# A two-layer graph attention kernel: the place of one bank copy among the exponentials, and the order of side work in turns 1, 2 and the last full turn

## The diff under test

In turns 3 to 31 ScalarE copies v0,0 after the exponentials of heads 0 and 1 instead of after those of heads 0 to 3. On TensorE, parts 0 of `attend` wait for the transposed copy of head 4 instead of head 5. In turn 2 ScalarE interleaves the transposed copies, the high parts of qk0,2 and qk0,3, the exponentials and the high parts of the attended values differently, and VectorE's low parts and inversions follow; in turn 1 VectorE makes the low part of h0 after the last scores. `norm0_apply` and `make_mask0` change places with low parts in turn 2, and in turn 31 job out1 comes after qk1 on TensorE and VectorE. Nothing is computed that was not computed before, and nothing is left out.

```diff
--- before.py
+++ after.py
@@ -634,29 +634,34 @@
                 S = STEPS * n
                 exps(S, 0)
                 exps(S, 1)
-                exps(S, 2)
-                exps(S, 3)
                 if n == 2:
+                    exps(S, 2)
+                    copy_turned(S - 1, 0)
                     job(n, ("qk0", 2))
-                    for h in range(4):
+                    for h in range(1, HEADS):
                         copy_turned(S - 1, h)
+                    job(n, ("qk0", 3))
+                    exps(S, 3)
                     exps(S, 4)
-                    copy_turned(S - 1, 4)
-                    copy_turned(S - 1, 5)
+                    attended_high(n, 1)
                     exps(S, 5)
+                    attended_high(n, 2)
+                    job(n, ("turn0", 0))
                 else:
                     job(n, ("v0", 0))
+                    exps(S, 2)
+                    exps(S, 3)
                     exps(S, 4)
                     exps(S, 5)
                     for h in range(HEADS):
                         copy_turned(S - 1, h)
                     job(n, ("qk0", 1))
                     job(n, ("qk0", 2))
-                job(n, ("qk0", 3))
+                    job(n, ("qk0", 3))
+                    job(n, ("turn0", 0))
+                    for part in range(PARTS):
+                        attended_high(n, part)
                 S = STEPS * n + 1
-                job(n, ("turn0", 0))
-                for part in range(PARTS):
-                    attended_high(n, part)
                 exps(S, 0)
                 exps(S, 1)
                 exps(S, 2)
@@ -665,7 +670,7 @@
                 job(n, ("v1", 0))
                 exps(S, 5)
                 for h in range(HEADS):
-                    if h == 4:
+                    if h == (3 if n == 2 else 4):
                         job(n, ("turn1", 0))
                     copy_turned(S - 1, h)
                 if n == 2:
@@ -942,10 +947,10 @@
             attended_low(1, 2)
             take_scores(3, (0, 1, 2))
             invert(3, 0)
-            h0_low(1)
             take_scores(3, (3, 4))
             invert(3, 1)
             take_scores(3, (5,))
+            h0_low(1)
             job(1, ("out0", 0))
             norm1_moments(1)
             invert(3, 2)
@@ -974,17 +979,25 @@
                 norm0_x_moments(n + 2)
                 norm0_x(n + 2)
                 norm0_relu(n + 2)
-                invert(S, 3)
-                invert(S, 4)
-                invert(S, 5)
-                if n > 2:
+                if n == 2:
+                    job(n, ("qk0", 3))
+                    job(n, ("turn0", 0))
+                    invert(S, 3)
+                    invert(S, 4)
+                    attended_low(n, 1)
+                    invert(S, 5)
+                    attended_low(n, 2)
+                else:
+                    invert(S, 3)
+                    invert(S, 4)
+                    invert(S, 5)
                     job(n, ("qk0", 1))
                     job(n, ("qk0", 2))
-                job(n, ("qk0", 3))
-                job(n, ("turn0", 0))
+                    job(n, ("qk0", 3))
+                    job(n, ("turn0", 0))
+                    for part in range(PARTS):
+                        attended_low(n, part)
                 S = STEPS * n + 1
-                for part in range(PARTS):
-                    attended_low(n, part)
                 take_scores(S, (0, 1, 2, 3))
                 invert(S, 0)
                 take_scores(S, (4, 5))
@@ -998,15 +1011,21 @@
                 h0_low(n)
                 invert(S, 5)
                 job(n, ("turn1", 0))
-                norm0_apply(n + 2)
-                make_mask0(n + 1)
                 if n == 2:
                     job(n, ("qk0", 0))
-                job(n, ("out1", 0))
+                norm0_apply(n + 2)
+                if n > 2:
+                    make_mask0(n + 1)
+                if n < G - 1:
+                    job(n, ("out1", 0))
                 job(n, ("qk1", 0))
                 job(n, ("qk1", 1))
                 if n > 2:
                     job(n, ("qk0", 0))
+                if n == 2:
+                    make_mask0(n + 1)
+                if n == G - 1:
+                    job(n, ("out1", 0))
 
 
             S = STEPS * G
@@ -1081,7 +1100,7 @@
                             pe.wait_ge(job_drained[bank_of(("v0", t), n - 1)], drained(n - 1, ("v0", t)))
 
 
-                    pe.wait_ge(probsT_written, heads_to(S - 2, HEADS - 1))
+                    pe.wait_ge(probsT_written, heads_to(S - 2, HEADS - 1 if part else HEADS - 2))
                     if part == 2:
                         before = (n, ("qk0", 2)) if exists(n) else (n - 1, ("v0", 1))
                         pe.wait_ge(job_drained[1], drained(*before))
```

## The computation

```python
def reference(x, adj, ...):
    h = jnp.maximum(_layernorm(x, axis=-1), 0.0)
    x = x + _L0_gnn_ref(h, adj, gamma, beta, w_qkv, w_out, b_out)   # 8 heads, own layernorm of h
    h = jnp.maximum(_layernorm(x, axis=-1), 0.0)
    x = x + _L1_gnn_ref(h, adj, Wq, Wk, Wv, Wo, bo)                 # 4 heads
    return x
# each layer: q, k, v = h @ w;  scores = q k^T * 64**-0.5, masked by adj;
#             softmax over keys;  out = probs @ v;  out @ w_out + bias
```

## The kernel as it stood

| | before |
|---|---|
| median of 3 runs | 1111.67 us (1111.52 to 1113.07) |
| the profiled execution: time, span | 1112.34 us, 1110.5 us |
| PE busy | 1092.6 us (98%) |
| DVE, ACT, POOL busy | 867.4 (78%), 815.1 (73%), 557.9 us (50%) |
| granted TensorE clock | full (1.0), 9 in every one of the 40 slices |
| exponentials L526, 128x256 | 768, mean 497 ns |
| chain that ended last | PE 75%, ACT 15% (probs L526 11%, values L574 1%), issue 4%, DVE 4% |
| copies of values L574 | 64, 569 to 607 ns |
| longest waits before a TensorE instruction, as the profile names them | PEld <- issue: head L1136 12.8 us, jobs L1167 10.8 us, head L1097 8.0 us |

### Profiler output for the unedited kernel

How to read it: one execution, slowest core, us unless ns; L and a number is a source line. 1 busy time by engine, 2 the same in 40 slices (tenths; PEclk the granted TensorE clock), 3 DMA queues, 4 the chain that set the end, 5 groups by cost and what they waited for, 6 DMA issues and landing times.

```text
span 1110.5 us, 28748 instructions
## 1 busy us (share of the span) xinstructions
PE 1092.6 (98%) x9912; PEld 982.1 (88%) x9912; DVE 867.4 (78%) x3046; ACT 815.1 (73%) x2379; POOL 557.9 (50%) x656
## 2 busy tenths in 40 slices
PE   8999999999999999999999999999999999999998
PEld 8888998888988889988889898889888898988987
DVE  7878787887887787878878878878788788787545
ACT  6777776776867867767768678677677686786765
POOL 5755544645445545446454455454464544554533
PEclk9999999999999999999999999999999999999999
DMA  5010011011010010110110100101101101100000
GB/s 178 23 37 16 23 35 35 14 35 35 23 35 25 23 35 23 35 35 14 35 35 23 35 25 23 35 23 34 35 14 35 35 23 35 30 18 25 23 11 30
DMA packets 47774, 34.88 MB, mean 31 GB/s; under 512 B 19472, under 2 KB 46864, under 8 KB 47632
## 3 DMA queue, kind: packets, MB, share of 16 engines
q1 hardware_dynamic: 47344, 33.04, 10.3%
q10 hardware_dynamic: 288, 0.00, 0.0%
HBM read 24.64 MB, written 8.39 MB: 30 GB/s over the span
## 4 chain that ended last, share of the span: by engine, by line
PE 75%; ACT 15%; issue 4%; DVE 4%; POOL 1%; DMA 0%; POOLq 0%; ACTq 0%; DVEq 0%
PE jobs L1167 32%; PE head L1167 11%; ACT probs L526 11%; PE head L1097 10%; PE head L1159 7%; PE head L1136 7%; PE jobs L1097 5%; PE head L1248 2%; ACT qk_hi L567 2%; ACT values L574 1%; DVE qk_lo L821 1%; ACT probsT L535 1%; DVE probs L737 1%; DVE shift L737 1%; POOL probs L381 0%
## 5 line engine op out<-in xcount | busy, mean ns | idle before, releaser
L381 POOL TENSOR_TENSOR probs<-probs,inverse 128x512 f32<-128x512 f32 x384 | 395.8, 1054 | 480.4 <-DVE inverse L748 434.2
L526 ACT ACTIVATE probs<-probs,shift 128x256 f32<-128x256 f32 x768 | 379.8, 497 | 91.6 <-DVE shift L737 91.6
L737 DVE CUSTOM_DVE_ANT_0 probs<-head,mask 128x256 f32<-128x256 f32 x768 | 271.4, 418 | 2.6 <-PE head L1136 2.4
L535 ACT ACTIVATE probsT<-head 128x512 f32<-128x512 f32 x384 | 195.2, 588 | 1.3 <-PE head L1159 1.1
L1159 PE MATMUL head<-identity,probs 128*128 128x128 f32 x1536 | 180.0, 273 | 2.3 <-POOL probs L381 0.9
L1159 PEld LDWEIGHTS head<-identity,probs 128*128 128x128 f32 x1536 | 170.3, 141 | 7.8 <-POOL probs L381 2.6
L526 ACT ACTIVATION_READ_ACCUMULATOR probs<-probs,shift 128x1 f32 x768 | 144.6, 188 | 0.0
L1097 PE MATMUL head<-probsT,values 128*64 128x256 f32 x1008 | 116.1, 382 | 2.5 <-ACT probsT L535 2.5
L1136 PE MATMUL head<-qk_hi 64*128 64x256 f32 x768 | 117.5, 301 | 1.0 <-DVE qk_lo L825 1.0
L821 DVE TENSOR_TENSOR qk_lo<-jobs,qk_hi 128x512 fp32r<-128x512 f32 x95 | 62.8, 687 | 67.5 <-ACT qk_hi L567 67.5
L1167 PE MATMUL jobs<-h0T_hi,weights_hi 128*128 128x256 f32 x380 | 109.2, 287 | 4.1 <-ACT values L574 0.8
(11 more groups left out here) (132 smaller groups left out, 2700.0 us busy)
## 6 DMA issues: line engine op xcount, KB each, us to landing
x_in<-in_x SPq DMA_DIRECT2D x32, 256.0 KB, 3.0
x_again<-in_x SPq DMA_DIRECT2D x32, 256.0 KB, 2.8
out_x<-y SPq DMA_DIRECT2D x31, 256.0 KB, 2.2
adj<-in_adj SPq DMA_DIRECT2D x64, 64.0 KB, 2.6
weights<-in_w SPq DMA_DIRECT2D x8, 128.0 KB, 3.3
weights<-in_w SPq DMA_DIRECT2D x1, 768.0 KB, 7.8
weights<-in_w SPq DMA_DIRECT2D x1, 512.0 KB, 5.5
weights<-in_wo SPq DMA_DIRECT2D x1, 512.0 KB, 6.4
```

What stands on the lines that cost most here:

```text
L381: pool.tensor_tensor(head, head, inverse[:, S % 2, h, :].unsqueeze(2).to_broadcast([P, T, N]), ALU.mult).then_inc(probs_written, 1)
L526: last = act.activation(head, head, ACT.Exp, bias=shift[:, S % 2, h, t:t + 1], scale=-1.0, accum_out=sums[:, S % 2, h, t:t + 1])
L535: act.activation(probsT[:, S % 2, h, :, :], head_bank[h][:, :].rearrange("p (t n) -> p t n", t=T), ACT.Copy).then_inc(probsT_written, 1)
L737: last = dve.tensor_tensor_reduce(out=probs[:, k, h, t, :], in0=head_bank[h][:, t * N:(t + 1) * N], in1=mask[:, t, :], scale=-SCALE, scala ...
```

## On the chip

Change in run time: -1.3%.

| | before | after |
|---|---|---|
| median, first chip | 1111.6 us (1111.34 to 1113.07, 4 runs) | 1097.49 us (1097.23 to 1097.9, 4 runs) |
| ratio, 95% interval | | 0.9871 (0.9854 to 0.9888) |
| another chip, beside each other (last three experiments) | 1111.96 us (7 runs) | 1097.14 us (4 runs), ratio 0.9866 (0.9852 to 0.9881) |
| span of the profiled execution | 1110.5 us | 1095.6 us |
| steady turn, attend to attend | 33.90 us | 33.50 us |

What follows compares the result with a forecast made beforehand. TensorE, busy for 98% of the span, was taken as the bound, so only its gaps could be won. 0.35 us a turn over 29 turns, 10.2 us, plus 1 us for other turns gave 1100.5 us, 8 in 10 between 1096.5 and 1105.5.

Steps and rivals of the forecast that it cites:

- The first gap: TensorE before job qk0,1 in a steady turn: held behind ScalarE's copy of v0,0; moving the copy gains 0.31 us a turn.
- the second gap: TensorE before attend in a steady turn: held by head 5's transposed copy; awaiting head 4 gains another 0.1 us.
- The reserve: In steady turns: 0.35 us a turn taken from 0.31 to 0.41, for what small start costs remain.
- The allowance for the other turns: Turns 1, 2 and the last full turn: new orders touch a few waits once each; 1 us allowed.
- The other side: ScalarE stalls 0.3 us a turn at v0,0's copy, delaying attend: gains cancel or 1115 us; chances 0.05 within 0.2%, 0.03 slower.

Runs made afterwards that it cites:

- last three experiments: Changed kernel again, 1097.14 us; changed kernel with v0,0's copy behind three heads instead of two, 1097.23 us; changed kernel with turns 1 and 31 put back, 1096.95 us.

## Review

### Why the prediction was right, and which terms were mis-sized

The forecast was 1100.5 us, with 1096.5 to 1105.5 and faster at 0.92; measured were 1097.49 us against 1111.6 before, a gain of 14.1 us where 11.2 were forecast. The first gap was a wait, as predicted, but a longer one; the second gap was no wait; and the two errors nearly cancel.

**The main cause** is that in each steady turn TensorE no longer waits for ScalarE. Two releases stood in a row on one list of ScalarE: job qk0,1 waits for the copy of v0,0 out of the PSUM bank that they share, and attend for the last of six transposed copies. The change brings the first forward and loosens the second (attend's part 0 waits for head 4's copy instead of head 5's). The turn fell from 33.90 to 33.50 us, and 27 such turns account for 10.85 of the 14.9 us that the span lost. With both steady edits and nothing else the kernel took 1100.21 us where the kernel before, on that chip, took 1113.15.

**The first gap.** The prediction said that qk0,1 starts 0.31 us late, because the four exponentials ahead of the copy keep the bank full, and that the copy moved forward would end the wait. The mechanism was right: the changed kernel has no such wait left. The size was not: it put the earliest start at 2.62 us after the first transpose, from the transposes' own spacing, and with the bank free the start is at 2.54 us. The wait was 0.39 us (2.93 less 2.54). The spacing inside a run of one kind of instruction is not the distance to the next kind; the floor is read from a kernel, or from a turn, in which nothing holds the next one.

**The second gap.** The prediction took 0.10 us before attend for a wait for the copy of head 5, and credited the milder wait (head 4's copy) with it. This is the step that failed. With the milder wait alone the distance from turn0, the four transposes ahead of attend, to attend stayed at 0.53 us and the kernel took 1112.26 us beside 1113.15 (ratio 0.9992, interval reaching to 1.0001). Its trace is 0.9 us shorter behind turn 30, where two attends wait less for ScalarE's copies; the steady turns stayed as they were. The edit nevertheless matters, in another way. With the copy of v0,0 moved alone, attend was held at 0.15 us after ScalarE's last transposed copy, as TensorE now arrived 0.39 us earlier and ScalarE did not; the gap moved from before qk0,1 to before attend and the kernel gained 1.7 us, ratio 0.9984. The prediction did say that TensorE would arrive at 507.40 with head 5's copy ending at 507.64, and that head 4's releases it in time, so its sum passed the gain on rightly; what it did not draw from these numbers is that neither edit works without the other. Alone they are worth 1.7 and 0.9 us, together 12.9 us. In the changed kernel attend starts at 533.29 us and head 5's copy ends at 533.52, so without the milder wait attend would be held.

**Luck in the sum.** 0.31 and 0.10 us make 0.41, and the turn became 0.40 us shorter. But the first gap was 0.39 us and the second was no gap. Both misreadings come from the transposes' spacing, which puts the end of 24 of them 0.08 us too late and that of four of them 0.10 us too early. That the two nearly cancel is luck.

**The reserve.** From 0.31 to 0.41 us a turn the prediction took 0.35 "for what small start costs remain". The measured turn is 0.40 us shorter, the whole of the first gap of 0.39, so nothing should have been held back: 29 times 0.05 us are 1.5 us. The allowance for the other turns was too small by about 2 us. Together that is 3.5 us, where the gain was forecast 2.9 us too small by the medians and 3.7 by the spans of the profiled executions.

**The other turns.** 1 us was allowed for turns 1, 2 and the last full turn without reading their rows. Alone they gave 3.0 us (1110.18 beside 1113.15). In turn 2 the trace before shows TensorE idle for 0.48 and 1.28 us for transposed copies and for 1.00 us for a low part, each printed beside the instruction that waited; the first two are gone in the changed kernel and the third is 0.72 us. The low part of h0 in turn 1 and the place of out1 in turn 31 gave nothing: with them put back the kernel took 1096.95 us beside 1097.14. Which of the moves inside turn 2 gives which part was not tried one by one; the trace says 1.8 us up to attend, where the copies come earlier, and some 1.1 us behind it.

**The other side.** The rival was that ScalarE would reach the copy before TensorE had finished v0,0 and stall 0.3 us a turn. TensorE ended v0,0 at 526.04 and the copy began at 526.12, with no idle time ahead of it. The margin of 0.08 us is small (the prediction had reckoned 0.09), but with the copy one head later, where the margin is some 1 us, the time was the same (1097.23 us beside 1097.14), so there was nothing to lose or to win between these places. The copy has a deadline: behind two or three heads it meets it and the turn lasts 33.50 us, behind four, with the milder wait, it misses it and the turn lasts 33.91. The prediction also said that heads 2 and 3, coming later, would not hold up VectorE's inversions. The lists of waits agree: VectorE waited 6.7 us in 7 times for ScalarE there before, and 6.1 us in 8 times after.

**Busy time misled a little.** Stretch of 200 to 500 us, columns us, PE busy (x instructions), PEld busy, DVE, ACT, POOL, clock, DMA share, GB/s; before, then after:

```profile
200.00:500.00 300.00, 298.82 (x2732) 268.91 (x2732) 240.71 (x837) 221.39 (x648) 149.60 (x178) 1.00 0.10 29
```

```profile
200.00:500.00 300.00, 300.00 (x2762) 272.23 (x2760) 244.79 (x854) 225.19 (x664) 151.06 (x180) 1.00 0.10 29
```

PE was idle for 1.18 of 300 us by the first row, 0.4%, and yet the same work now takes 1.2% less. The profile's matmul ends are modelled and cover short gaps: the transposes are drawn 2.78 us long although the next product can start after 2.54, so of the 0.39 us only 0.15 show as idle PE (500.01 + 2.78 = 502.79, and qk0,1 starts at 502.94). The gaps appeared mostly as waits of the weight loads (10.8 us in 31 pieces, against 0.8 us of the products). PEld's busy time rose from 268.91 to 272.23 us, by 1.2%, as the work in the stretch did. The Trainium skill says in "Perfetto Trace Analysis", Identifying the Most-Contended Engine, that matmul busy share is no good measure of the distance to the limit, and names the busy share of weight loads among the measures to use instead. These two rows agree (PE 298.82 to 300.00, PEld 268.91 to 272.23).

The same page of the Trainium skill, Optimization Strategy, says that a gap that repeats on the engine that should be full can mean too little SBUF or PSUM for the next tile. The trace agrees in that it was an occupied PSUM bank that held qk0,1, but more room was not needed: by its new place the copy ends 0.81 us after the first transpose (526.12 + 0.57 against 525.88) instead of 2.78 (502.79 against 500.01).

### What to carry to other kernels

When one engine's in-order list releases another engine at two points of a loop, and the list is as long as before up to the second point, removing the first wait only moves the gap: look for the next release on the same list and reckon how much earlier it comes, before a gap is counted as a gain. Here attend started only 0.02 us later than its own release would have let it, so nearly all of the first gain hung on that release. Try edits of such a chain together, too, since here each alone was worth 0.1 to 0.2% and the pair 1.2%. And read the first and last turns as closely as the steady one: one odd turn gave 2.9 us, as much as seven steady ones.

### What the runs showed that was not expected

- The distance from one kind of TensorE instruction to the next is not the spacing inside a kind. Transposes follow each other at 0.109 us. Behind 24 of them the first fp32r product starts 2.54 us after the first transpose (2.62 by the spacing), behind 24 other transposes come more transposes after 2.62 us, and behind the 4 of turn0 attend's product starts after 0.53 us (0.43 by the spacing), with nothing to wait for in any of these cases. Behind the four transposes of turn1 the fp32r product starts after 0.35 us (522.49 to 522.84 in the kernel before), 0.08 us before the spacing would have it, as behind the 24.
- A copy that ends on ScalarE lets TensorE go 0.15 us later: 507.40 to 507.55 for attend, and 502.79 to 502.94 for qk0,1 in the kernel before.
- The kernel before took 1111.6, 1113.15 and 1111.96 us in three series, a spread about as large as the effect of the copy alone and larger than that of the wait alone; only runs beside each other tell such effects. The traces give a part of it: the same steady turns lasted 33.90 us in one and 33.93 in another, and 27 times 0.03 us are 0.8 us. Why is not known.
